# Key-value products as 64x64 diagonal blocks in a vision-transformer tower

**Profiler page.** One profiled execution on the slowest core, in us unless ns is written; L12 is line 12 of the kernel. 1 busy time (PEld: TensorE's weight loads), 2 busy tenths in 40 slices (PEclk: granted clock), 3 DMA queues, 4 the chain that ended last, 5 costly groups with the idle time before them and its releaser, 6 DMA issues. The chain is left out here.

```text
span 1718.9 us, 32368 instructions
## 1 busy us (share of the span) xinstructions
PE 1517.9 (88%) x10035; PEld 1457.8 (85%) x10035; DVE 1029.5 (60%) x2479; ACT 871.5 (51%) x3121; POOL 110.8 (6%) x240
## 2 busy tenths in 40 slices
PE   5899999999999999999999999999999986572143
PEld 5899999999999999999999999999999985421122
DVE  6755555555555555555555555555555435727776
ACT  3455555555555555555555555555555545502310
POOL 0000000000000000000000000000000000000000
PEclk9999999999999999999999999999999996585568
DMA  8211111111111111111111111111100002683018
GB/s 198 71 43 43 42 41 41 41 41 41 41 41 41 41 41 41 41 41 41 41 41 41 41 41 41 41 41 41 41 9 10 10 10 99 194 183 106 0 46 254
DMA packets 74484, 99.36 MB, mean 58 GB/s; under 512 B 16592, under 2 KB 60624, under 8 KB 73424
## 3 DMA queue, kind: packets, MB, share of 16 engines
q1 hardware_dynamic: 72160, 96.91, 19.7%
q10 hardware_dynamic: 2288, 2.00, 0.6%
HBM read 73.17 MB, written 25.69 MB: 58 GB/s over the span
## 5 line engine op out<-in xcount | busy, mean ns | idle before, releaser
L613 ACT ACTIVATE ffn<-ffn 128x196 f32<-128x196 f32 x1024 | 329.3, 322 | 236.5 <-PE ffn L504 236.0
L504 PE MATMUL ffn<-x_t_hi,pat_w_hi 128*128 128x392 f32 x1024 | 360.3, 352 | 1.7 <-DVE x_t_lo L772 1.7
L504 PE MATMUL ffn<-x_t_hi,pat_w_lo 128*128 128x392 f32 x1024 | 348.4, 340 | 0.0
L504 PE MATMUL ffn<-x_t_lo,pat_w_hi 128*128 128x392 f32 x1024 | 348.0, 340 | 0.0
L435 PE MATMUL gen<-qkvu_w_hi,h_t_hi 128*98 128x256 f32 x768 | 216.0, 281 | 1.6 <-ACT q_t L571 1.2
L435 PE MATMUL gen<-qkvu_w_hi,h_t_lo 128*98 128x256 f32 x768 | 215.7, 281 | 0.0
L435 PE MATMUL gen<-qkvu_w_lo,h_t_hi 128*98 128x256 f32 x768 | 215.5, 281 | 0.0
L504 PEld LDWEIGHTS ffn<-x_t_hi,pat_w_hi 128*128 128x128 f32 x1024 | 192.8, 188 | 2.0 <-DVE x_t_lo L772 2.0
L613 ACT ACTIVATION_READ_ACCUMULATOR ffn<-ffn 128x1 f32 x1024 | 193.9, 189 | 0.0
L504 PEld LDWEIGHTS ffn<-x_t_lo,pat_w_hi 128*128 128x128 f32 x1024 | 193.7, 189 | 0.0
L504 PEld LDWEIGHTS ffn<-x_t_hi,pat_w_lo 128*128 128x128 f32 x1024 | 192.6, 188 | 0.0
(11 more groups left out here) (190 smaller groups left out, 2829.5 us busy)
## 6 DMA issues: line engine op xcount, KB each, us to landing
raw<-in_x_dram SPq DMA_DIRECT2D x752, 56.0 KB, 2.0
h_dram<-h SPq DMA_DIRECT2D x128, 98.0 KB
process_nat<-ocess_input_weights_dram SPq DMA_DIRECT2D x8, 1024.0 KB, 4.8
process_t<-h_dram SPq DMA_DIRECT2D x4, 1568.0 KB
out_dram<-process_t SPq DMA_DIRECT2D x8, 784.0 KB
h_early<-h_dram SPq DMA_DIRECT2D x3, 1568.0 KB
out_dram<-h_early SPq DMA_DIRECT2D x6, 784.0 KB
pat_nat<-_ffn_input_patterns_dram SPq DMA_DIRECT2D x1, 2048.0 KB, 16.2
```

The costliest lines, as they stand in the source:

```text
L504: last = pe.matmul(fb[f % FFN_BANKS][:, 0:T2], a[:, d, f * P:(f + 1) * P], b[:, d, :], start=n == 0, stop=n == 3 * s.halves - 1)
L613: last = act.activation(cols, cols, ACT.Gelu, accum_out=gelu_sum[:, par, at:at + 1])
```

**Old kernel.**

| What | Value |
|---|---|
| Median of 3 runs | 1721.93 us (1718.42 to 1723.77) |
| The profiled execution: its own time, its span | 1720.63 us, 1718.9 us |
| Matmuls (PE) busy | 1517.9 us, 88% of the span, 10035 rows |
| Weight loads (PEld) busy | 1457.8 us, 85% |
| VectorE (DVE) busy | 1029.5 us, 60% |
| ScalarE (ACT) busy | 871.5 us, 51% |
| GpSimd (POOL) busy | 110.8 us, 6% |

**Computes.**

```python
q = jax.nn.relu(proj(Wq)) / scale            # (image, head, token, 16)
k = jax.nn.relu(proj(Wk)) / scale
v = proj(Wv)
kv = jnp.einsum('bhlk,bhlv->bhkv', k, v)     # one 16x16 table for each head
out = jnp.einsum('bhlk,bhkv->bhlv', q, kv)
out = _srms_norm(out) * u
```

**Modification.** Each 128x128 product becomes two products of 64 key columns by 64 value columns, the two blocks on the diagonal. The first (u = 0) is written to partitions 0 to 63 of the bank, the second (u = 1) to partitions 64 to 127, both at the same 64 columns, so four image halves take 256 columns of the bank. The mask is applied by two instructions of 64 partitions and 4x64 columns. The parts of `kv` off these blocks are set to zero once by GpSimd at the start; the first mask waits for it.

```diff
+        HALF_P = P // 2
+        def half_p(u):
+            return slice(u * HALF_P, (u + 1) * HALF_P)
...
                 for img in range(PAIR):
                     for m in range(s.halves):
-                        at = (img * s.halves + m) * P
+                        at = (img * s.halves + m) * HALF_P
                         for t in range(2):
-                            last = pe.matmul(gb[1][:, at:at + P], k[:, img, t, m * P:(m + 1) * P],
-                                             v[:, img, t, m * P:(m + 1) * P], start=t == 0, stop=t == 1)
+                            for u in range(2):
+                                cols = slice(m * P + u * HALF_P, m * P + (u + 1) * HALF_P)
+                                last = pe.matmul(gb[1][half_p(u), at:at + HALF_P], k[:, img, t, cols],
+                                                 v[:, img, t, cols], start=t == 0, stop=t == 1)
...
                     dve.wait_ge(consts, 5)
+                    dve.wait_ge(kv_cleared, 1)
...
-                dve.tensor_tensor(kv[:].rearrange("p i m d -> p (i m) d"),
-                                  gb[1][:].rearrange("p (n d) -> p n d", n=n),
-                                  w.head_mask[:].unsqueeze(1).to_broadcast([P, n, P]), ALU.mult).then_inc(kv_masked, 1)
+                for u in range(2):
+                    last = dve.tensor_tensor(kv[half_p(u)].rearrange("p i m d -> p (i m) d")[:, :, half_p(u)],
+                                             gb[1][half_p(u), 0:n * HALF_P].rearrange("p (n d) -> p n d", n=n),
+                                             w.head_mask[half_p(u), half_p(u)].unsqueeze(1).to_broadcast([HALF_P, n, HALF_P]),
+                                             ALU.mult)
+                last.then_inc(kv_masked, 1)
...
+            pool.memset(kv[:], 0.0).then_inc(kv_cleared, 1)
```

More of the change, by code:

```diff
@@ L179, in tower @@
         mats_in = [sem(f"{n}_in") for n in "qkvuo"]
-        consts = sem("consts_made")
+        consts, kv_cleared = sem("consts_made"), sem("kv_cleared")
         summed, averaged, centred = sem("rows_summed"), sem("rows_averaged"), sem("weights_centred")
```

**Predicted.** The prediction took TensorE to bound the kernel: 27 us won by overlap, less 6 us for switches and some for imperfect overlap, gave a net 16 us and 1706 us, 1692 to 1730 us in 8 of 10 cases.

**After the run.** The kernel now needs 1.0% less time.

The kernel after took 1704.06 us (median of 4 runs, 1700.91 to 1707.24), the kernel before 1722.45 us beside it: a ratio of 0.9897, with a 95% interval of 0.9872 to 0.9922, about 18 us faster. The profiled execution took 1700.91 us, its span is 1699.2 us.

The account below looks back on a forecast made before the run.

Parts of the forecast that it names:

- TensorE sets the pace there: From 200 to 1400 us TensorE is busy 1194.81 of 1200 us, so product costs are paid in full, 32 times.
- The gross gain: In each pair's products, two 64-wide rows run side by side: 0.85 us instead of 1.70, 27 us over 32 pairs.
- The passage between whole and half rows: Around each pair's products, switching between whole and halved array twice costs 0.18 us a pair, 6 us in all.
- imperfect overlap: In each pair's products, side-by-side rows overlap incompletely, taking some more of the gain, about 5 us.
- The mask and the clearing are free: On VectorE two half-column masks take about 0.69 us, up to a microsecond more hidden; clearing is one early instruction elsewhere.
- The net: Whole kernel: a gain of 16 us after switches and imperfect overlap, ending at 1706 us.
- The other side: In the products, no overlap and a row floor of about 60 ns: 0.4 us more a pair, near 1734 us; slower 0.24.

**Why the prediction was right, and which of its terms were off.**

The main cause of the measured gain is that two half-width products run side by side on TensorE. (A row is one record of a matmul in the trace; each float32 matmul leaves two.) In the kernel after, two rows of 64 columns take 58.5 ns together, where one row of 128 columns took 112 ns; with the same instructions issued one output half after the other, a single row takes 58.5 ns, the products of a pair take 1.83 instead of 1.09 us, and the kernel takes 1729.5 instead of 1704.06 us.

**TensorE sets the pace there.** Right. Whatever a kernel added to or took from the products of a pair came back 32 times, within 0.03 us a pair. The stretch from the last matmul ahead of the products to the second behind them, and the time from one pair to the next (means over the second to the thirtieth of these times):

| Kernel | stretch, us | difference from before | pair to pair, us | difference from before |
|---|---|---|---|---|
| before | 2.15 | | 43.12 | |
| after | 1.64 | -0.51 | 42.60 | -0.52 |
| products of before, new mask and clearing | 2.15 | 0.00 | 43.10 | -0.02 |
| after, all rows of one output half, then all of the other | 2.39 | +0.24 | 43.35 | +0.23 |
| 64 key columns by all 128 value columns, halves in turn | 2.46 | +0.31 | 43.40 | +0.28 |
| after, the products computed twice | 2.57 | +0.43 | 43.53 | +0.41 |

**The gross gain, predicted as 27 us.** Right. Before, 16 rows of 112 ns are 1.79 us; after, 16 twos of 58.5 ns (a two is one row for each half) are 0.94 us, and 32 times the difference of 0.86 us is 27 us. That nothing is won without the overlap was right too. Both parts are needed: alternation with full-width value columns took 1728.52 us, narrow blocks without alternation 1729.5 us, each slower than the 1722 us before. The Trainium skill, in "TensorEngine Tiling (Array Packing)", Key Properties, says that different tiles of the array can load weights and multiply in parallel; by the 7 ns between the starts in these traces it holds for the two column halves, with float32.

**The passage between whole and half rows.** The prediction took 6 us for it and about 5 more for imperfect overlap, 11 in all. The sum was right and its parts were not, so that it came out is luck: the 5 us had no row behind them, and the 6 rested on a gap read wrongly. It read 0.09 us of switching in the kernel before, from the 0.27 us gap behind the group. But there the last row of the group is followed by the next start after only 30 ns instead of 112, and the long gap gives back just that (the record of the matmul between them is longer by the same 82 ns, 423 instead of 341): 2.15 us for the whole stretch is 16 rows of 112 ns and two gaps of 0.18 us, with nothing left for a switch. The 106 ns a row that the prediction used was low for the same reason. In the kernel after, 16 twos of 58.5 ns and two gaps of 0.18 us would be 1.30 us, and it takes 1.64: the passage there and back costs 0.35 us (0.346 before rounding). It lies in four places: 0.09 us in the gap ahead, 0.05 behind the first two rows, 0.10 behind the last two, 0.11 in the gap behind. Doubling the rows of a group did not change it, and a second group in each pair cost 0.36 us more a pair, 12 us in all. Over 32 pairs the passage eats 11 us of the 27. The overlap itself costs nothing that these runs show: a two takes the 58.5 ns that a single row takes where one half's rows come one after another. The Trainium skill, in "TensorEngine Tiling (Array Packing)", Key Properties, says that changing the tiling mode drains TensorE; it gives no time, and these runs put 0.35 us on it, under the assumption, which no run isolated, that draining is what the four gaps are. The weight loads fit it: before, the group's first load started 0.18 us ahead of its first matmul; after, the loads pause for 0.26 us and begin only with it.

**The mask and the clearing are free.** Right in effect, a little off in size: two masks take 0.86 us instead of the about 0.69 predicted. They end 1.2 us before the heads need them, and with the mask and the clearing alone the kernel took 1720.56 us, a ratio of 0.9991 (0.9979 to 1.0004).

**The net.** 27 less 11 is 16 us, and 1706 us was predicted; measured was 18 us, with an interval of 13 to 22 us from the ratio, which holds 16. In the two profiles 19.7 us lie between the spans. About 16.7 of these are the products, 0.52 us in each of 32 pairs. The other 3.0 lie in three places. 0.9 us come from the time between the first two pairs' products (41.83 us before, 40.38 after, where 0.5 of the difference are the products' own). This time goes with the granted clock from 40 to 90 us and not with the change: in the profiles of all seven kernels it is 40.4 to 40.6 us in the three with a mean of 0.97 of full there, the mask alone among them, and 41.5 to 42.2 us in the four with 0.93. 0.3 us lie ahead of the first pair's products. Another 1.8 us are in what follows the last pair's products (334.6 and 332.8 us from the second matmul behind them), whose code is the same. Differences of this size come without any cause in the products: the same part took 337.1 us with the products of before and the new mask, and 335.9 us with the new products computed twice. What makes them stays open.

**The other side.** The way to a slower kernel, 1734 us, was that the halves do not overlap and every row has a floor of about 60 ns. The first of the two did not come: two starts 7 ns apart show the overlap, and with 58.5 ns for two rows no such floor holds from a row on one half to a row on the other. Whether one holds on the same half can't be told here: where rows of one half follow each other, a row of 64 columns costs 58.5 ns, which is near that floor and near half of the 112 ns for 128 columns as well, and no run had narrower rows. The kernel with all rows of one output half ahead of the other's comes near this case, and it took 1729.5 us.

**What to carry to other kernels.**

Where only diagonal blocks of a product are used and TensorE is full, compute them as half-size blocks and issue neighbours to different output halves in turn: the blocks halve the columns' work only if they also run side by side. Do it in long groups, since each passage to half rows and back cost 0.35 us here: with 53 ns won on each whole float32 row of 128 columns (112 less 58.5), a group would pay from about 7 such rows on, an estimate from these numbers that no run tested (this one had 16). To price rows in a full engine, add up from a start well before the group to one well behind it: single gaps at the border mislead, as 30 and 263 ns in a row did in the kernel before.

**What the runs showed of the hardware.**

- Two float32 rows with 64 stationary columns each, on different output halves, start 6 to 7 ns apart. At 64 moving columns the two cost together what one costs alone on one half, 58.5 ns; at 128 they cost 110 ns, about what one row with all 128 stationary columns costs (112 ns). One half row alone at 128 moving columns was not run.
- Where the order changed from the lower half to the upper one inside a group, no passage had to be paid: the distances stay between 4 and 59 ns. Three short starts, the first of them after the thirteenth row of 16, say that rows of both halves overlapped a few rows around the border. The row that the first short start belongs to takes 270 ns, as the first row of each half does where they alternate, and all the others behind the group's first take 222; so the first row for the upper half seems to have started while three for the lower half that come ahead of it in the program had not.
- A mask on 64 partitions by 256 columns took 422 ns, one on 128 by 512 took 694 ns: half the partitions and half the columns cost 61% of the time.
